# Last stage of a decoder kernel: the second expert product as three short-format matmuls, with the mixing weight in W2 and both experts summed in PSUM

**Profile.** One profiled execution on the slowest core, in us unless ns is written; L12 is line 12 of the kernel. 1 busy time (PEld: TensorE's weight loads), 2 busy tenths in 40 slices (PEclk: granted clock), 3 DMA queues, 4 the chain that ended last, 5 costly groups with the idle time before them and its releaser, 6 DMA issues.

```text
span 1767.6 us, 21946 instructions
## 1 busy us (share of the span) xinstructions
PE 1486.3 (84%) x6660; PEld 1060.9 (60%) x6661; DVE 1052.8 (60%) x2219; ACT 718.8 (41%) x1463; POOL 509.2 (29%) x476
## 2 busy tenths in 40 slices
PE   7978979999999989999832999649786999399996
PEld 3433746777677767767621666424364776288885
DVE  3577757887878868886730222351846888734432
ACT  1100036777667667766600222123213766243320
POOL 0344323444444434443324222110002444100000
PEclk9999999999999999999955999869889999799998
DMA  9002053443334333433332121320003342132210
GB/s 309 4 1 92 1 146 95 100 118 81 72 73 96 83 73 72 96 84 72 87 148 82 60 65 60 109 73 1 0 18 78 72 92 53 61 142 102 77 62 12
DMA packets 56819, 138.00 MB, mean 78 GB/s; under 512 B 9549, under 2 KB 28365, under 8 KB 53134
## 3 DMA queue, kind: packets, MB, share of 16 engines
q1 hardware_dynamic: 53262, 127.30, 26.1%
q0 software_dynamic: 3456, 9.46, 1.5%
HBM read 56.99 MB, written 16.81 MB: 42 GB/s over the span
## 4 chain that ended last, share of the span: by engine, by line
PE 68%; DVE 16%; issue 5%; DMA 4%; ACT 3%; POOL 2%; SPq 1%; ACTq 0%; DVEq 0%; POOLq 0%
PE psum L1504 6%; PE psum L780 6%; PE psum L824 6%; PE psum L794 5%; PE psum L1492 5%; PE psum L1131 4%; PE psum L755 4%; PE psum L1150 4%; PE psum L813 3%; PE psum L752 3%; PE psum L759 3%; PE psum L1277 3%; DVE hyena_mem L695 2%; DMA at_qd<-at_qn 2%; PE psum L562 2%
## 5 line engine op out<-in xcount | busy, mean ns | idle before, releaser
L391 POOL TENSOR_TENSOR shared_mem<-shared_mem 128x512 f32<-128x512 f32 x320 | 332.9, 1041 | 476.6 <-DVE shared_mem L939 476.6
L872 ACT ACTIVATE shared_mem<-psum,at_negmax 128x512 f32<-128x512 f32 x320 | 220.4, 689 | 189.7 <-DVE at_negmax L930 181.5
L930 DVE TENSOR_REDUCE at_negmax<-psum 128x1 f32<-128x512 f32 x320 | 218.8, 684 | 103.5 <-PE psum L780 102.9
L780 PE MATMUL psum<-at_kd,at_qd 128*128 128x512 f32 x640 | 231.3, 443 | 22.5 <-DMA at_qd<-at_qn 22.2
L879 ACT ACTIVATE at_ph<-psum 128x512 fp32r<-128x512 f32 x320 | 190.5, 595 | 77.0 <-PE psum L824 74.6
L824 PEld LDWEIGHTS psum<-ident,shared_mem 128*128 128x128 f32 x1280 | 157.6, 141 | 98.2 <-issue 85.4
L945 DVE TENSOR_TENSOR at_pl<-psum,at_ph 128x512 fp32r<-128x512 f32 x320 | 214.9, 672 | 2.7 <-ACT at_ph L879 2.7
L824 PE MATMUL psum<-ident,shared_mem 128*128 128x128 f32 x1280 | 193.4, 274 | 3.5 <-DVE at_pl L945 3.2
L413 POOL TENSOR_TENSOR ln_var<-ln_mv,eps_col 128x4 f32<-128x4 f32 x28 | 6.9, 245 | 472.2 <-DVE ln_mv L407 465.6
L794 PE MATMUL psum<-at_ph,at_vd 128*128 128x512 f32 x320 | 128.1, 400 | 5.1 <-DVE at_pl L945 4.9
L794 PE MATMUL psum<-at_pl,at_vd 128*128 128x512 f32 x320 | 126.8, 396 | 0.0
(11 more groups left out here) (226 smaller groups left out, 2361.8 us busy)
## 6 DMA issues: line engine op xcount, KB each, us to landing
at_kd<-at_kn SPq DMA_DIRECT2D x160, 256.0 KB, 4.4
at_qd<-at_qn SPq DMA_DIRECT2D x160, 128.0 KB, 2.3
tail_mem<-in_se_w SPq DMA_DIRECT2D x8, 1152.0 KB, 7.2
tail_mem<-in_se_w SPq DMA_DIRECT2D x8, 1028.0 KB, 4.9
sorted_x<-hyena_mem SPq DMA_DIRECT2D x1, 5140.0 KB, 25.2
late_mem<-sorted_x SPq DMA_DIRECT2D x40, 128.5 KB, 2.1
shared_mem<-in_mo_w SPq DMA_DIRECT2D x8, 512.0 KB, 3.8
late_mem<-in_mo_w SPq DMA_DIRECT2D x1, 4096.0 KB, 15.6
```

The source lines that it names most:

```text
L391: gp.tensor_tensor(at_p[:, m % 4, :], at_p[:, m % 4, :], at_rinv[:, m % 16:m % 16 + 1].broadcast_to([P, L]), ALU.mult).then_inc(s("pn"), 1)
L780: mm = pe.matmul(psum[:, m % 2, :], at_qd[:, u % 2, h, qt * P:(qt + 1) * P], at_kd[:, u % 2, h, part, :], start=part == 0, stop=part == 1)
L872: a.activation(at_p[:, m % 4, :], psum[:, m % 2, :], ACT.Exp, bias=at_negmax[:, m % 2:m % 2 + 1], accum_out=at_sum[:, m % 16:m % 16 + 1]). ...
L930: v.tensor_reduce(at_negmax[:, m % 2:m % 2 + 1], psum[:, m % 2, :], AX.X, ALU.max, negate=True).then_inc(s("max"), 1)
```

**Timings so far.**

| what | value |
|---|---|
| time, median of 3 runs | 1770.5 us (1765.46 to 1771.06) |
| the profiled execution | 1769.38 us, span 1767.6 us |
| TensorE matmul busy (PE) | 1486.3 us, 84% |
| TensorE weight load busy (PEld) | 1060.9 us |
| VectorE busy (DVE) | 1052.8 us |
| ScalarE busy (ACT) | 718.8 us |
| granted TensorE clock, mean | 0.938 |

**Task.**

```python
rw = jax.nn.softmax(x.mean(axis=1) @ Wr + br, axis=-1)
rw_tok = jnp.repeat(rw, s, axis=0)
tk_w, tk_i = jax.lax.top_k(rw_tok, TOP_K)            # TOP_K = 2
tk_w = jax.nn.softmax(tk_w, axis=-1)
h = jax.nn.gelu(jnp.einsum('nd,edf->enf', x_flat, W1) + b1[:, None, :], approximate=False)
expert_out = jnp.einsum('enf,efd->end', h, W2) + b2[:, None, :]   # D 256, F 1024
...
out = jnp.einsum('ne,end->nd', cw, expert_out).reshape(b, s, d)
y = out + x
# normalised, times gamma, plus beta; outside: x = layernorm(x + that)
```

**Change tried.** Every expert of every batch gets a running number k = 2b + m. The hidden tile goes from the Gelu into a ring of four f32 tiles, from which ScalarE copies a high part and VectorE a remainder, both fp32r. W2 is split likewise, multiplied by the mixing weight as it is split. The second product is three fp32r matmuls for every f32 one of before; the second expert goes on accumulating in the PSUM banks of the first, so that VectorE adds once per batch. TensorE's order is now: first product of k, second product of k - 1. The biases b1 and b2 are loaded on their own, b2's weighted sum is put on the tokens ahead of time, and VectorE's normalisation of a batch is cut into parts that lie between the hidden tiles of the next one.

```diff
-                        for tt in range(4):
-                            if b + m >= 1:
-
-                                pe.wait_ge(s("add"), 12 * b + (4 if m else -4) + tt + 1)
-                            for ft in range(8):
-                                mm = pe.matmul(psum[:, 4 + tt, 0:D], se_h[:, m, ft, tt * P:(tt + 1) * P],
-                                               se_w2[:, par, m, ft * D:(ft + 1) * D], start=ft == 0, stop=ft == 7)
-                            mm.then_inc(s("y"), 1)
+            def second(k):
+
+                b, m = k // 2, k % 2
+                pe.wait_ge(s("hl"), 8 * k + 8)
+                pe.wait_ge(s("ul"), k + 1)
+                for tt in range(4):
+                    if m == 0 and b >= 1:
+                        pe.wait_ge(s("add"), 4 * (b - 1) + tt + 1)
+                    for ft in range(8):
+                        for hp, w in ((0, se_w2h), (1, se_w2h), (0, se_w2l)):
+                            mm = pe.matmul(psum[:, 4 + tt, 0:D],
+                                           se_hs[:, m, hp, ft, tt * P:(tt + 1) * P], w[:, m, ft * D:(ft + 1) * D],
+                                           start=m + ft + hp == 0 and w is se_w2h, stop=m == 1 and ft == 7 and w is se_w2l)
+                    mm.then_inc(s("y"), 1)
+
+            for k in range(2 * B):
+                b, m = k // 2, k % 2
+                pe.wait_ge(s("xl"), b + 1)
+                pe.wait_ge(s("wl"), k + 1)
+                for ft in range(8):
+                    hold(pe, s("gelu"), 8 * k + ft - 3)
+                    for j in range(DK):
+                        for w, xp in ((se_w1h, 0), (se_w1h, 1), (se_w1l, 0)):
+                            mm = pe.matmul(psum[:, ft % 4, :], w[:, m, j * FF1 + ft * P:j * FF1 + (ft + 1) * P],
+                                           se_xs[:, b % 2, xp, j, :], start=j + xp == 0 and w is se_w1h,
+                                           stop=j == 1 and w is se_w1l)
+                    mm.then_inc(s("h"), 1)
+                if k >= 1:
+                    second(k - 1)
+            second(2 * B - 1)
...
+            def split_w2(k):
+
+                b, m = k // 2, k % 2
+                a.wait_ge(s(f"u{m}"), 16 * b + 16)
+                a.activation(se_w2h[:, m], se_w2[:, m], ACT.Identity, bias=se_zero[:, 0:1],
+                             scale=se_cwb[:, b, m:m + 1]).then_inc(s("uh"), 1)
+
+            def split_h(k, ft):
+
+                a.wait_ge(s("gelu"), 8 * k + ft + 1)
+                a.activation(se_hs[:, k % 2, 0, ft], se_hraw[:, ft % 4], ACT.Copy).then_inc(s("hh"), 1)
...
+            for k in range(2 * B):
+                m = k % 2
+                for ft in range(8):
+                    a.wait_ge(s("h"), 8 * k + ft + 1)
+                    hold(a, s("hl"), 8 * k + ft - 3)
+                    a.activation(se_hraw[:, ft % 4], psum[:, ft % 4, :], ACT.Gelu, bias=se_b1[:, m, ft:ft + 1]).then_inc(s("gelu"), 1)
+                    if ft == 0:
+                        hold(a, s("y"), 4 * (k - 1))
+                    else:
+                        split_h(k, ft - 1)
+                    if ft == 2 and k == 0:
+                        split_w1(1)
+                split_h(k, 7)
+                if 1 <= k < 2 * B - 1:
+                    split_w1(k + 1)
+                if m == 1 and k + 1 < 2 * B:
+                    split_x(k // 2 + 1)
+                split_w2(k)
...
+            for k in range(2 * B):
+                b, m = k // 2, k % 2
+                for ft in range(8):
+                    v.wait_ge(s("hh"), 8 * k + ft + 1)
+                    v.tensor_tensor(se_hs[:, m, 1, ft], se_hraw[:, ft % 4], se_hs[:, m, 0, ft], ALU.subtract).then_inc(s("hl"), 1)
+                    if k == 0 and ft == 2:
+                        rest_w1(1)
+                    if m == 1 and b >= 1 and ft in (1, 2, 4, 5):
+                        finish(b - 1, (1, 2, 4, 5).index(ft))
+                if 1 <= k < 2 * B - 1:
+                    rest_w1(k + 1)
+                if m == 1 and k + 1 < 2 * B:
+                    rest_x(b + 1)
+                rest_w2(k)
+                if m == 1 and b >= 1:
+                    finish(b - 1, 4)
+                if k == 0:
+                    prepare(0)
+                if m == 1 and k + 1 < 2 * B:
+                    prepare(b + 1)
+                if m == 0 and b >= 1:
+                    add_out(b - 1)
```

More of the change, by code:

```diff
@@ L227, in build @@
         fl_kv = c(2, P)
[L229 to L232, removed]
+        se_xs = place("se_xs", 0, [P, 2, 2, DK, L], F32R)
+        se_hs = place("se_hs", 4096, [P, 2, 2, 8, 512], F32R)
+        c = Carve(tail_mem, 20480 - 4096)
         se_mean = c(DK, B)
@@ L245, in build @@
         se_cwb = c(B, 2)
-        se_bias = c(2, D)
+        se_zero = c(1)
         se_t4 = c(DK, B)
[L248 to L255, removed]
+        se_keep = c(2, 4, D)
+        se_hraw = c(4, 512)
+        se_b2 = c(2, 2, D)
+        se_b1 = c(2, 8)
+        c.at = -(-c.at // 16) * 16
+        se_w1 = c(2, DK * FF1)
+        se_w2 = c(2, 8 * D)
+        at_w1, at_w2 = 4096 + c.at - 2 * 8 * D - 2 * DK * FF1, 4096 + c.at - 2 * 8 * D
+        se_w1l = place("se_w1l", at_w1, [P, 2, DK * FF1], F32R)
+        se_w2l = place("se_w2l", at_w2, [P, 2, 8 * D], F32R)
+        se_w1h = place("se_w1h", 4096 + c.at, [P, 2, DK * FF1], F32R)
+        se_w2h = place("se_w2h", 4096 + c.at + 2 * DK * FF1, [P, 2, 8 * D], F32R)
+        assert 4096 + c.at + 2 * DK * FF1 + 2 * 8 * D <= REGION
         ld_const, ld_x, ld_hy, ld_ctx = (sem(n) for n in ("ld_const", "ld_x", "ld_hy", "ld_ctx"))
@@ L271, in build @@
         sems("fl", "w step q sig k v den recip vec col con alloc clip max smx rsum comp turn kcopy vcopy kv kvm out gated outmm added biased")
-        sems("se", "w0 w1 u0 u1 step mean rl exp pick cwmm cwc hi lo h gelu y bias add affine")
+        sems("se", "w0 w1 u0 u1 b2 step mean rl exp pick cwmm cwc bias xh xl wh wl uh ul h gelu hh hl y keep pre add affine")
         store = sem("store")
@@ L1450, in sequence_sync @@
             sp.wait_ge(s("pick"), 1)
-            for b in range(B):
-                if b >= 2:
[L1454 to L1466, removed]
+            for k in range(2 * B):
+                b, m = k // 2, k % 2
+                e = sp.value_load(se_picki[0:1, bass.ds(k, 1)], min_val=0, max_val=E8 - 1)
+                if k >= 2:
+                    sp.wait_ge(s("h"), 8 * (k - 1))
+                    sp.wait_ge(s("gelu"), 8 * (k - 1))
+                one, two = (I[n][bass.ds(e, 1)].rearrange("o p n -> (o p) n") for n in ("se_w1", "se_w2"))
+                sp.dma_start(se_w1[:, m], one[:, 0:DK * FF1]).then_inc(s(f"w{m}"), 16)
+                sp.dma_start(se_b1[:, m], one[:, DK * FF1:DK * FF1 + 8]).then_inc(s(f"w{m}"), 16)
+                if b >= 1:
+                    sp.wait_ge(s("b2"), 32 * b)
+                if b >= 2:
+                    sp.wait_ge(s("pre"), b - 1)
+                sp.dma_start(se_b2[:, b % 2, m], two[:, 8 * D:9 * D]).then_inc(s("b2"), 16)
+                if k >= 2:
+                    sp.wait_ge(s("y"), 4 * (k - 1))
+                sp.dma_start(se_w2[:, m], two[:, 0:8 * D]).then_inc(s(f"u{m}"), 16)
         def sequence_tensor(pe):
@@ L1514, in sequence_scalar @@
             a.activation(se_m[0:1, 5, :], se_m[0:1, 4, :], ACT.Exp).then_inc(s("exp"), 1)
[L1516 to L1539, removed]
+            def split_x(b):
+                if b >= 2:
+                    a.wait_ge(s("h"), 16 * (b - 1))
+                a.activation(se_xs[:, b % 2, 0], x_feat[:, :, b * L:(b + 1) * L], ACT.Copy).then_inc(s("xh"), 1)
@@ new lines, in split_w1 @@
+            def split_w1(k):
+                b, m = k // 2, k % 2
+                a.wait_ge(s(f"w{m}"), 32 * b + 32)
+                a.activation(se_w1h[:, m], se_w1[:, m], ACT.Copy).then_inc(s("wh"), 1)
+            def split_w2(k):
+                b, m = k // 2, k % 2
+                a.wait_ge(s(f"u{m}"), 16 * b + 16)
+                a.activation(se_w2h[:, m], se_w2[:, m], ACT.Identity, bias=se_zero[:, 0:1],
+                             scale=se_cwb[:, b, m:m + 1]).then_inc(s("uh"), 1)
@@ new lines, in split_h @@
+            def split_h(k, ft):
+                a.wait_ge(s("gelu"), 8 * k + ft + 1)
+                a.activation(se_hs[:, k % 2, 0, ft], se_hraw[:, ft % 4], ACT.Copy).then_inc(s("hh"), 1)
+            split_x(0)
+            split_w1(0)
+            a.wait_ge(s("bias"), 1)
+            for k in range(2 * B):
[16 more added lines that the diff above has]
+                split_w2(k)
@@ L1543, in sequence_vector @@
             norm_vector(v, 4, groups=range(3, 4))()
+            v.memset(se_zero[:, 0:1], 0.0)
             v.wait_ge(S["at", "qd"], 2048 + 64 * 8)
@@ L1570, in sequence_vector @@
             v.tensor_copy(se_cwb, psum[:, 1, 0:2 * B].rearrange("p (b s) -> p b s", s=2)).then_inc(s("bias"), 1)
[L1572 to L1580, removed]
@@ L1582, in sequence_vector @@
-            low("x", 0)
```

(73 more changed lines are left out.)

**Estimate beforehand.** The prediction took TensorE, running the two products unbroken, to bound the kernel where the change acts: 1770.5 us before, less 10 us for the second product, plus 2 us for hiccups, gives 1762 us, between 1752 and 1776.

**After the run.** Change in run time: -1.2%.

The changed kernel takes 1747.9 us (median of 4 runs, 1744.19 to 1748.91) beside 1770.17 us of the kernel before (4 runs): ratio 0.9876, 95% interval 0.9853 to 0.9898. That is 22 us less, about two and a half times the 8.5 us that were forecast.

What follows compares the result with a forecast made beforehand.

Steps and rivals of the forecast that it cites:

- the 8.5 us that were forecast: Whole kernel: forecast as 1770.5 us before, less 10 us, plus 2 us, giving 1762 us.
- That TensorE bounds the stage: Last stage, 1573 to 1750.6 us: the chain of waits is one unbroken run of TensorE's two products.
- That the splitting fits beside it: Added splitting, last stage: about 14 us an expert on ScalarE and 18 on VectorE, beside TensorE's 23.7 us.
- the allowance of 2 us for hiccups: Whole kernel: 2 us added to the forecast time for hiccups.
- The start: Load, high part and remainder of the first weights: same length but for a small bias load, up to 1 us.
- the tail: The part behind the last product: 17 us, claimed to stay.
- 130 ns for one short-format matmul of 256 columns: Second product: each matmul with its own weight load takes 130 ns, so 96 take 12.5 us an expert.
- 10 were forecast: Second product: 1.3 us less an expert than the 13.8 us before, 10 us over eight experts.
- the way to a slower kernel that the forecast named: Second product: load and matmul take 150 ns or more, 14.4 us an expert, kernel 1777 us; slower by over 0.3%: 0.15.
- the first product's rate per column, 116 ns: Second product: at the first product's 232 ns for 512 columns, a 256-column matmul would take 116 ns.

**Why the forecast had the direction right and the size wrong.**

**The main cause.** The time fell because an expert's second product, which is on the chain of waits from end to end, takes 96 short-format matmuls at 120 ns, 11.51 us, in place of 64 f32 passes at 216 ns, 13.8 us. That is 18.4 us over eight experts. With that product alone put back to f32 and everything else of the change kept, the kernel took 1765.29 us beside 1766.58 us before (ratio 0.9995, 0.9985 to 1.0005): the order, the mixing weight in W2, the sum in PSUM and the cut-up norms gain nothing that the medians can show, at most the 2.7 us that the interval leaves.

**That TensorE bounds the stage, right.** The chain after is as unbroken as before, and once the first weights were split TensorE waited 0.4 us in all, up to the end of its last product.

**That the splitting fits beside it, right, and the allowance of 2 us for hiccups too much.** In the last stage ScalarE's busy time rose from 64.8 to 112.2 us and VectorE's from 97.7 to 144.1 us. That is 14 and 18 us an expert, as the forecast had estimated. The Gelu waits 18.0 us for VectorE, none of which reaches TensorE. The start, from the landing of the weights to the first matmul, is 4.4 beside 4.5 us; the tail is 16.8 beside 17.0 us.

**The step that failed: 130 ns for one short-format matmul of 256 columns.** It measured 120 ns, and the gain of the second product was 18.4 us where 10 were forecast. The forecast asked for the price of a weight load, took busy time over count for the pace of matmuls, which it is not in short blocks, and read it off groups with narrow moving operands: 132 ns for 128 columns in the attention's projection, 142 ns for 8 columns in the routing logits, 150 ns in transposes. The timeline of the kernel before, matmuls alone, shows what such a quotient holds (start us, length us, engine, line, what, count):

```profile
500.39 1.05 PE L759 MATMUL psum<-shared_mem 128*128 128x128 f32 x8
501.28 0.60 PE L824 MATMUL psum<-ident,shared_mem 128*128 128x128 f32 x4
```

Eight matmuls are drawn 1.05 us long, but the next block starts 0.89 us after they did: 111 ns each. The rest is the recorded end of the last one, 275 ns long, that runs under its successor. In a block of 96 this end is nothing; in a block of 8 it adds a fifth, and in the transposes, of which a block has four, two fifths:

```profile
975.76 0.60 PE L1140 MATMUL psum<-ident,late_mem 128*128 128x128 f32 x4
976.19 1.03 PE L1150 MATMUL psum<-late_mem 128*128 x4
```

They are drawn 0.60 us long and were followed after 0.43 us, 109 ns each by their recorded starts. So the way to a slower kernel that the forecast named, 150 ns for load and matmul together as in these transposes, rested on the same reading. The Trainium skill, Perfetto Trace Analysis, section Tensor Engine Instruction (MATMUL, LD_WEIGHTS), says that the end of a TensorE instruction is an estimate of the profiler from its size and not observed. These rows agree, in that drawn matmuls overlap.

The routing logits add a second error, blocks at different clocks in one mean:

```profile
485.88 1.85 PE L1087 MATMUL psum<-shared_mem,x_feat 128*128 128x8 f32 x16
487.58 0.72 PE L780 MATMUL psum<-at_kd,at_qd 128*128 128x512 f32 x2
...
891.95 3.58 PE L1087 MATMUL psum<-shared_mem,x_feat 128*128 128x8 f32 x16 [0.75 <-ACT x_feat L457]
```

The first block started 1.70 us ahead of the next: by their recorded starts the first two matmuls lie 30 ns apart, all others 112 ns. The other block took 3.58 us, 213 ns from start to start, and its window shows the clock at half:

```profile
891.95:895.50 3.55, 3.55 (x16) 3.48 (x16) 0.00 (x0) 0.00 (x0) 0.00 (x0) 0.50 1.11 468
```

So the rows held 109 to 112 ns for a load with its narrow matmul at the full clock, read rightly, and a bound of 130 ns had no ground. With the first product's rate per column, 116 ns, which the forecast named and then set aside, the gain would have come out as 8 x (13.8 - 96 x 0.116) = 21 us; with the measured 120 ns it is 18.4 us. The other 4 us of the 22 measured are the 1.8 us of the small rest below, the 1.4 us by which the stage began earlier, and the difference between single executions.

**What sets the pace.** With the same columns cut into matmuls of other widths, one followed the other at the full clock after 111 ns at 64 columns, 111 ns at 128, 120 ns at 256 and 227 ns at 512. The routing logits, f32 with 8 columns, were 112 ns apart too. So there is a floor, whatever the width, for a matmul that loads 128 stationary columns: 111 ns, and 213 ns at half the clock, with 64 columns as with 8. In the kernel before, the matmuls that open the last stage move 8 columns in f32 as well, but their stationary operand has one column (timeline rows of the loads and the matmuls, then the window: length; busy PE, PEld, DVE, ACT, POOL; clock, DMA share, GB/s):

```profile
1532.36 0.46 PEld L1474 LDWEIGHTS psum<-se_wr,tail_mem 128*1 128x1 f32 x16 [4.11 <-issue]
1532.39 0.55 PE L1474 MATMUL psum<-se_wr,tail_mem 128*1 128x8 f32 x16 [3.74 <-DVE tail_mem L1552]
...
1532.39:1532.95 0.56, 0.55 (x16) 0.43 (x16) 0.00 (x0) 0.00 (x0) 0.00 (x0) 0.50 0.00 0
```

Without the recorded end of the last one, 0.17 us, fifteen distances take 0.38 us: 25 ns each at half the clock, beside 213 ns with 128 stationary columns. So the floor is no fixed price of a pair of instructions but goes with the stationary columns, as a weight load does; that a one-column matmul also writes one row of PSUM in place of 128 is not told apart from it. The Trainium skill, TensorE: Matmul & The Clock Gate, section LDWEIGHTS (loading the stationary operand), gives a load as its columns divided by 1.2 in ns, an estimate of 107 ns for 128 columns. The 111 ns measured at the full clock agree within 4 ns; the 213 ns at half the clock do not follow it, and there the measurement decides.

From 256 to 512 columns the 107 ns more are the columns alone, at 2.4 GHz. At 512 columns these last 213 ns, far above the floor, and the matmul took 14 ns more; at 256 they last 107 ns, and it took 13 ns more. So at 256 columns the moving columns and a constant of some 13 ns seem to set the pace already, 9 ns above the floor; what the constant is stays open.

**The small rest.** The steady first product went from 22.30 us for two experts to 10.91 us for one, 0.5 us less a batch; with the first batch, 25.08 us before and 24.72 us after, that is 1.8 us in all. With the second product alone back in f32 it stayed at 10.89 us, so the short format of the second product is not its cause; the order and the place of the buffers, which that run kept, are left. Which, was not tried. By the recorded starts it is spread over all matmuls, 228 to 241 ns apart before and 227 after, and is no single wait. The stage also began 1.4 us earlier, with the same code ahead of it.

**What to carry to other kernels.**

Three short-format products for one f32 product pay where they take fewer ns on TensorE, and here that hangs on the width: with 256 columns 3 x 120 ns replaced 2 x 216 ns, with 128 the 3 x 2 x 111 ns that they would need made the kernel 3% slower than with f32. Price a matmul by the distance from a block's start to the next one's, in a stretch at the clock in question, and not by busy time over count of short blocks, nor by the count in a short window. Here, where TensorE is the whole chain, some 47 us more on each of two half-idle engines delayed it nowhere, with one product between a split and its use; other distances were not tried.

**What the runs showed of the hardware that was not expected.**

The clock fell under narrow matmuls though TensorE was recorded as never idle. With the second product cut into matmuls of 64 columns, in one run, the granted clock was 1.00 from 1573.3 to 1576.3 us, and 0.50 (1.2 GHz) from 1582.3 us to the end of the stretch at 1651 us, with TensorE recorded busy all the time; each later stretch began at 1.00 and it fell again. The first product between them brought it back: 48 matmuls of 512 columns took 12.6 to 13.6 us there, beside 10.9 us at the full clock, and twelve matmuls of 64 columns took 1.33 us before a fall and 2.56 us behind it. With 128 columns the clock stayed at 1.00 in every window of 10 us from 1560 to 1800 us. A window wholly of such matmuls, in the same columns as above:

```profile
1568.60:1589.90 21.30, 21.30 (x193) 21.30 (x193) 10.70 (x10) 9.14 (x12) 0.00 (x0) 1.00 0.01 2
```

With 64 columns the kernel took 2294.75 us, where 111 ns a matmul throughout would have given 1994 us. What in the narrow matmuls lowers the clock was not tried. A full bar of PE in the trace is no promise of the full clock; the granted clock has to be read beside it.
